# Half of the shared expert's blocks moved from the routing stage into the routed experts' stage

### Which function is being tuned?

```python
xn = layernorm(x)                                   # 16 x 1024 tokens of 256 numbers, float32
s = attention(xn)                                   # 16 heads, causal, rope
# mixture of experts on the same xn
shared = (silu(xn @ Wg) * (xn @ Wu)) @ Wd * sigmoid(xn @ shared_gate_w)   # Wg, Wu: 256 x 512, Wd: 512 x 256
probs = softmax(xn @ gate_w)                        # 64 experts
w, idx = top_k(probs, 8); w /= w.sum()
# each expert: its first 128 tokens only
routed = sum over the chosen experts of w * ((silu(xn @ Eg) * (xn @ Eu)) @ Ed)   # Eg, Eu: 256 x 128, Ed: 128 x 256
out = x + s * silu(routed + shared)
```

### What does the change do?

`feed_forward` becomes `route_tokens` and goes through pairs of blocks. It still normalises, transposes and routes both blocks, but runs the shared expert's products for the first block of a pair only. For the second it stores zeros in `y_dram` and keeps its sigmoid gate in SBUF (`gates`). The shared weights and the identity stay in SBUF over both stages. `experts` loads the transposed tokens of the odd blocks back, and TensorE runs a quarter of a block's gate/up products (`shared_up`) and a quarter of its down products (`shared_down`) in each expert's step; two blocks' gate/up and one block's down products go ahead of the first expert. The last 8 steps have no gate/up pieces and the last 4 no down pieces. Its result goes to `y_odd`. The PSUM tiles of the routed experts become single, to make room. In `attention`, two accumulating transfers a batch, issued by GpSimd, add `y_odd` to the loaded odd blocks before the gate's Silu.

```diff
-def feed_forward(nc, x, gate_w, ...)
+def route_tokens(nc, x, gate_w, ..., w_gu, w_down, gates, ident, waited, ...)
...
+                    sp.dma_start(y_b[i * 2 + 1], zeros[:, :, :]).then_inc(zeros_out, 16)
...
+            # VectorE, one pair
+                def work(i, first, last):
+                    choose(i, 0, first)
+                    gated(i, 0, first)
+                    pick(i, 0, first)
+                    if not last:
+                        moments(i + 1, 0, False)
+                    gated(i, 1, first)
+                    if not last:
+                        moments(i + 1, 1, False)
+                    choose(i, 1, first)
+                    if not last:
+                        normalise(i + 1, 0, False)
+                    gated(i, 2, first)
+                    weigh(i, 0, first)
+                    pick(i, 1, first)
+                    if not last:
+                        normalise(i + 1, 1, False)
+                    gated(i, 3, first)
+                    count(i, 0, first)
+                    weigh(i, 1, first)
+                    count(i, 1, first)
...
+            # ScalarE, one pair
+                def work(i, first, last):
+                    weights(i, 0, first)
+                    gate(i, 0, first)
+                    gate(i, 1, first)
+                    weights(i, 1, first)
+                    gate(i, 2, first)
+                    gate(i, 3, first)
+                    if not last:
+                        turned(i + 1, 0, False)
+                        turned(i + 1, 1, False)
...
+            # TensorE, one pair
+                def work(i, first, last):
+                    route(i, 0, first)
+                    up(i, 0, first)
+                    up(i, 1, first)
+                    route(i, 1, first)
+                    up(i, 2, first)
+                    up(i, 3, first)
+                    if not last:
+                        turn(i + 1, 0, False)
+                    tally(i, 0, first)
+                    if not last:
+                        turn(i + 1, 1, False)
+                    tally(i, 1, first)
+                    down(i, first, last)
...
 def experts(...)
-        ps_t = psum("ps_t", [P, 2, 512])
-        ps_gu = psum("e_ps_gu", [P, 2, 512])
-        ps_y = psum("ps_y", [P, 2, 512])
+        ps_t = psum("ps_t", [P, 512])
+        ps_gu = psum("e_ps_gu", [P, 512])
+        ps_y = psum("ps_y", [P, 512])
+        ps_f = psum("ps_f", [P, 2, 2, 512])
+        ps_d = psum("ps_d", [P, 512])
...
+            # TensorE
+                def shared_up(p, m, j, par, early):
+                    if not (early and p < 2):
+                        pe.wait_ge(f_act_done, p - 1)
+                    if j == 0:
+                        pe.wait_ge(f_in[par], (m - par) * 8 + 16)
+                    for k in range(2):
+                        for c in range(DC):
+                            f = k * IS + j * P
+                            last = pe.matmul(ps_f[:, j % 2, k, :], w_gu_s[:, c, f:f + P], f_xnT[:, par, c, :],
+                                             start=(c == 0), stop=(c == DC - 1))
+                    last.then_inc(f_gu_done, 1)
+
+                def shared_down(m, t, par, first):
+                    if t == 0:
+                        pe.wait_ge(f_act_done, (m + 1) * NJ)
+                    if not (first and t == 0):
+                        pe.wait_ge(f_y_done, m * BT + t)
+                    for j in range(NJ):
+                        last = pe.matmul(ps_d[:, (t % 2) * D:(t % 2 + 1) * D], f_act[:, par, j, t * P:(t + 1) * P],
+                                         w_down_s[:, j, :], start=(j == 0), stop=(j == NJ - 1))
+                    last.then_inc(f_down_done, 1)
+
+                def work(e, r, i, early, late):
+                    # transposes of xw, then:
+                    if not late:
+                        p, j, par = shared_piece(e, r)
+                        shared_up(p, i * 2 + (AHEAD_BLOCKS + r // NJ), j, par, False)
+                    # the expert's own gate/up, then:
+                    if not late or r < NJ:
+                        m = i * 2 + (AHEAD_BLOCKS - 1 + r // NJ)
+                        shared_down(m, r % NJ, (AHEAD_BLOCKS - 1 + r // NJ) % 2, False)
+                    # the expert's own down
+
+                for p in range(F0):
+                    shared_up(p, p // NJ, p % NJ, p // NJ % 2, True)
+                    if p >= NJ:
+                        shared_down(0, p % NJ, 0, True)
+                per_expert(pe, work)
...
+            # VectorE
+                for p in range(F0):
+                    gated(p, p // NJ, p % NJ, p // NJ % 2, True)
+                    if p in (2, 4):
+                        find_tiles((p - 2) // 2)
                 find_tokens(0)
...
 def attention(...)
+                        if g == 3:
+                            for j in range(2):
+                                pool.wait_ge(xd_in[j + 2], (b + 1) * 32)
+                                pool.sem_inc(waited, 1)
+                                pool.dma_start(y_d[:, j + 2], y_odd[bass.ds(b * BLK + j * 2 * P, 2 * P)]
+                                               .rearrange("(t p) d -> p t d", p=P), accum_op=ALU.add).then_inc(odd_in, 16)
...
+                        if j == 2:
+                            act.wait_ge(odd_in, (b + 1) * 32)
                         act.activation(gate[:, j], y_d[:, j], ACT.Silu).then_inc(gate_done, 1)
```

More of the change, by code:

```diff
@@ L132, in feed_forward, with per_pair @@
         table_b = table_dram.rearrange("(n t p) e -> n p t e", t=BT, p=P)
[L134 to L146, removed]
+        def per_pair(engine, step):
+            step(0, True, False)
+            with engine.Fori(1, PAIRS - 1) as i:
+                step(i, False, False)
+            step(PAIRS - 1, False, True)
         with nc.Block() as block:
@@ L159, in _ @@
                 sp.dma_start(w_down[:, :, :], shared_down_w.rearrange("(c p) f -> p c f", p=P)).then_inc(weights_in, 16)
[L161 to L172, removed]
+                sp.wait_ge(setup, 3)
+                def work(i, first, last):
+                    for u in range(2):
+                        n = i * 2 + u
+                        sp.wait_ge(xn_done, (n + 1) * BT)
+                        if not last:
+                            sp.dma_start(x_t[:, u], x_b[n + 2]).then_inc(x_in[u], 16)
+                        sp.dma_start(table_b[n, :, :, 0:D], xn[:, u]).then_inc(xn_out[u], 16)
+                    sp.dma_start(y_b[i * 2 + 1], zeros[:, :, :]).then_inc(zeros_out, 16)
+                per_pair(sp, work)
                 for u in range(2):
-                    sp.wait_ge(xn_out[u], 16 * (NBLK // 2))
+                    sp.wait_ge(xn_out[u], 16 * PAIRS)
+                sp.wait_ge(zeros_out, 16 * PAIRS)
             @block.gpsimd
@@ L187, in invert, with save @@
                     pool.tensor_tensor(rstd[:, u], var_eps[:, u], neg_half[:, :], ALU.pow).then_inc(rstd_done, 1)
-                def finish(n, u, i, early, last):
-                    if not last:
-                        invert(*following(n, u, i))
+                def save(n, u):
                     pool.wait_ge(wts_done, n + 1)
@@ L225, in turned, with weights @@
                     act_e.dma_start(xnT_dram[n], xnT[:, u]).then_inc(xnT_out[u], 16)
-                def work(n, u, i, early, last):
-                    if not early:
+                def weights(i, u, first):
+                    n = i * 2 + u
+                    if not first:
                         act_e.wait_ge(picked_done, n - 1)
@@ L244, in work, with gate @@
-                    if not early:
-                        act_e.wait_ge(y_out[u], i * 16)
-                    act_e.wait_ge(gate_done, n + 1)
+                def gate(i, j, first):
+                    if not (first and j < 2):
+                        act_e.wait_ge(act_done, i * NJ + (j - 1))
+                    act_e.wait_ge(gu_done, i * NJ + (j + 1))
+                    act_e.activation(silu[:, j % 2, :], ps_gu[:, j % 2, 0, :], ACT.Silu).then_inc(silu_done, 1)
+                def work(i, first, last):
[5 more added lines that the diff above has]
+                    gate(i, 3, first)
+                    if not last:
+                        turned(i + 1, 0, False)
+                        turned(i + 1, 1, False)
+                    if not first:
+                        act_e.wait_ge(y_out, i * 16)
+                    act_e.wait_ge(gate_done, i * 2 + 1)
@@ L247, in work @@
                     for t in range(BT):
                         if t % 2 == 0:
[L249 to L253, removed]
+                            act_e.wait_ge(down_done, i * BT + (t + 2))
@@ L261, in _, with moments @@
                 dve.memset(base[:, :], 0.0).then_inc(base_done, 1)
-                def moments(n, u, i, early):
+                def moments(i, u, first):
+                    n = i * 2 + u
                     dve.wait_ge(x_in[u], i * 16 + 16)
```

(200 more changed lines are left out.)

294 lines of the change are left out of this document (136 added, 158 removed).

### Where does the old version spend its time?

One profiled execution on the slowest core, in us unless ns is written; L12 is line 12 of the kernel. 1 busy time (PEld: TensorE's weight loads), 2 busy tenths in 40 slices (PEclk: granted clock), 3 DMA queues, 4 the chain that ended last, 5 costly groups with the idle time before them and its releaser, 6 DMA issues.

```text
span 4165.4 us, 79245 instructions
## 1 busy us (share of the span) xinstructions
PE 3571.0 (86%) x22400; PEld 1846.2 (44%) x22400; DVE 2544.2 (61%) x5861; ACT 1999.9 (48%) x4384; POOL 1604.4 (39%) x1991
## 2 busy tenths in 40 slices
PE   8999999945546999899898898989889898898997
PEld 5555555533322444444444344444444444344443
DVE  3444444432215777677777777777677777677775
ACT  2333333311102656565565655656565565555665
POOL 1111111146645444444454444444443443444431
PEclk9999999967767999999999999999999999999999
DMA  3222222246642232232223222232222222222221
GB/s 111 91 91 91 91 88 88 81 144 147 150 89 66 51 84 65 61 73 57 77 55 80 69 62 74 54 80 65 63 70 56 80 52 79 69 61 73 55 72 45
DMA packets 273933, 323.59 MB, mean 78 GB/s; under 512 B 81520, under 2 KB 198000, under 8 KB 273280
## 3 DMA queue, kind: packets, MB, share of 16 engines
q1 hardware_dynamic: 214112, 219.98, 19.0%
q0 software_dynamic: 54816, 81.91, 8.8%
q10 hardware_dynamic: 4608, 16.78, 1.0%
HBM read 115.44 MB, written 83.92 MB: 48 GB/s over the span
## 4 chain that ended last, share of the span: by engine, by line
PE 48%; DVE 9%; issue 7%; ACT 5%; SPq 1%; ACTq 0%; DVEq 0%; POOL 0%; DMA 0%; POOLq 0%
PE ps_o L1310 14%; PE ps_m L1278 11%; PE ps_s L1297 10%; PE ps_x L1252 5%; DVE mx L1143 5%; ACT probs L1088 3%; PE ps_m L1281 2%; PE ps_s L1300 2%; PE ps_x L1324 2%; PE ps_x L1266 2%; DVE s_d L1184 1%; DVE mx L1148 1%; ACT gate L1062 1%; DVE s_d L1188 1%; ACT L1062 0%
## 5 line engine op out<-in xcount | busy, mean ns | idle before, releaser
L1143 DVE TENSOR_REDUCE mx<-ps_m 128x1 f32<-128x512 f32 (+3 forms) x3072 | 1551.3, 551 | 680.2 <-PE ps_m L1281 464.7
L1088 ACT ACTIVATE probs<-ps_s 128x512 f32<-128x512 f32 (+3 forms) x3072 | 1302.2, 494 | 642.5 <-PE ps_s L1300 467.6
L1297 PE MATMUL ps_s<-qs,ks 99*128 99x512 bf16 (+3 forms) x3072 | 892.4, 337 | 159.8 <-ACT probs L1088 113.9
L1278 PE MATMUL ps_m<-ks,qs 96*128 96x512 bf16 (+3 forms) x3072 | 933.5, 335 | 34.3 <-DVE mx L1143 25.3
L1310 PE MATMUL ps_o<-probs,v 128*32 128x512 f32 (+3 forms) x6144 | 666.4, 506 | 0.1
L1297 PEld LDWEIGHTS ps_s<-qs,ks 99*128 99x128 bf16 x3072 | 287.7, 99 | 653.2 <-ACT probs L1088 381.0
L1278 PEld LDWEIGHTS ps_m<-ks,qs 96*128 96x128 bf16 x3072 | 297.2, 99 | 543.7 <-DVE mx L1143 378.2
L388 PE MATMUL ps_gu<-xnT,w_gu 128*128 128x512 f32 x1024 | 453.9, 599 | 10.9 <-DVE act L314 10.9
L1281 PE MATMUL ps_m<-mask_qk,ident_bf 128*128 128x128 bf16 x2048 | 449.9, 224 | 0.0
L1300 PE MATMUL ps_s<-mask_kq,ident_bf 128*128 128x128 bf16 x2048 | 425.0, 222 | 0.0
L990 POOL DMA_DIRECT2D oT<-o_norm x512 | 244.3, 485 | 271.8 <-DVE o_norm L1176 252.2
(11 more groups left out here) (111 smaller groups left out, 3921.6 us busy)
## 6 DMA issues: line engine op xcount, KB each, us to landing
qs<-part SPq DMA_DIRECT2D x1280, 32.0 KB, 2.0
ks<-part SPq DMA_DIRECT2D x1280, 32.0 KB, 2.0
x_t<-in_L_attn_x_dram SPq DMA_DIRECT2D x32, 512.0 KB, 4.2
table_dram<-xn SPq DMA_DIRECT2D x32, 512.0 KB, 3.0
xnT_dram<-xnT ACTq DMA_DIRECT2D x32, 512.0 KB, 2.8
y_dram<-y_t POOLq DMA_DIRECT2D x32, 512.0 KB, 3.4
e_w_gu<-fn_expert_gate_up_w_dram SPq DMA_DIRECT2D x64, 256.0 KB, 2.9
xT<-xnT_dram SPq DMA_DIRECT2D x32, 512.0 KB, 3.9
```

What stands on the lines that cost most here:

```text
L1088: act.activation(probs[:, u % 2, h, 0:w], ps_s[:, (u * GH + h) % NBUF, 0:w], ACT.Exp, scale=HD ** -0.5).then_inc(p_done, 1)
L1143: dve.tensor_reduce(mx[:, kh, h, qt:qt + 1], ps_m[:, c % NBUF, 0:w], AX_X, ALU.max).then_inc(mx_done, 1)
L1278: last = pe.matmul(ps_m[:, c % NBUF, 0:w], qs[g][0:NT, h, qt * P:(qt + 1) * P], ks[g][0:NT, h, kh * HALF:kh * HALF + w], start=True, stop= ...
L1297: last = pe.matmul(ps_s[:, (u * GH + h) % NBUF, 0:w], ks[g][0:NT + NPART, h, kt * P:(kt + 1) * P], qs[g][0:NT + NPART, h, q0:q0 + w], star ...
```

### What were the times without the change?

| what | value |
|---|---|
| time, median of 3 runs | 4169.98 us (4159.58 to 4170.26) |
| span of the profiled execution | 4165.4 us |
| TensorE (PE) busy | 3571.0 us, 86% |
| VectorE (DVE) busy | 2544.2 us, 61% |
| ScalarE (ACT) busy | 1999.9 us, 48% |
| GpSimd (POOL) busy | 1604.4 us, 39% |

### What happened to the run time?

Change in run time: -5.4%.

The changed kernel takes 3939.31 us (median; 3936.53 to 3942.73) against 4165.02 us of the kernel before in the same measurement: ratio 0.9461, 95% interval 0.9447 to 0.9474.

A forecast was written before the change was run, and what follows sets the result against it. TensorE bounds stage one, GpSimd's gathers and scatters the experts' stage, where TensorE becomes the limit. 4170 - 265 + 165 + 5 = 4075 us, leaning lower: predicted 4065 us, 4005 to 4125 us in 8 of 10 cases.

The forecast's parts named there:

- the length of the experts' stage with the pieces: Experts' stage: 56 steps at 7.5 us and 8 at about 5 us make 460 us against 295, 165 us lost.
- The pair in the routing stage: Stage one: a pair of blocks takes 36 us against 53, VectorE's chain showing; 265 us given back, not 341.
- The experts' stage before: Experts' stage of the old kernel: 295 us, paced by GpSimd's gathers and scatters and their landing, 4.6 us an expert.
- The step: Experts' stage: own work about 1.8 us at full clock plus pieces of 3.55 and 1.8 us; 7.5 us with hand-offs.
- The attention stage: Attention: two accumulating transfers a batch, ahead of a gate that comes late in the batch; 5 us allowed.
- The set-up of the experts' stage: Before the experts: 36 us of products done ahead fit into 70 us of mostly idle TensorE; set-up may shrink.
- The strongest way to a slower kernel: Experts' stage: single PSUM buffers, clock near 0.7, step 12 us, total about 4300 us; slower by over 0.3% given 0.08.

### Why was the prediction wrong?

The main cause of the 226 us: 341 us of TensorE work left a stage in which TensorE was busy for 279 of 300 us, and went to a stage in which TensorE was not the limit. The routing stage became 318 us shorter (859.7 to 541.6 us). The experts' stage, which had gone at the pace of its scatters, one every 5.0 us, took the work in for 86 us more between its first and last scatter (402.1 against 315.7 us) and 15 us more of set-up. With the moved products taken out of the experts' stage its scatters came back to 317.5 us.

The mechanism was foreseen: routing bound by TensorE, experts bound by the scatters, TensorE becoming the limit there with its clock back at full, the products done ahead lying in the set-up. What failed are sizes. The profiled executions differ by 231 us, where the terms added up to 95: the routing stage gave back 53 us more than was put down, the experts' stage lost 79 us less, the attention stage came out 19.5 us better, and the set-up, put at nothing, lost 15 us. The two largest steps that failed are the length of the experts' stage with the pieces (460 us forecast, 402 measured) and that of a pair in the routing stage (36 us, 32.9 measured).

**The pair in the routing stage (forecast 36 us, 265 us given back; measured 32.9 us, 318 us).** The chain of VectorE's selection, Exp, moments and normalisation does show, as was said, but it leaves TensorE waiting only 3.07 us a pair, where the forecast left 8 beside 28 us of work. The stage before was also taken as 845 us; its last store is issued at 859.7 us, which is 15 of the 53 us. That the chain shows so little is the work of the order by pairs. With the odd blocks' products moved but the blocks still in the old order, TensorE waited 11.1 us a pair for the normalised tokens, the granted clock fell to 0.82, the stage took 708.7 us, and the kernel 4108 us, only 1.3% under the kernel before. So 151 us came from the removal alone and 167 only with the new order. Whether the pair order gains anything without the move was not run; with TensorE busy 93% of that stage before, it could not have gained more than the remaining 7%, some 60 us.

The Trainium skill, "TensorE: Matmul & The Clock Gate", Part 1, says of the clock that "the default state is throttled, and activity releases the throttle". The trace agrees: after the 11.1 us wait eight transposes took 1.97 us, and 1.04 us where TensorE had been busy just before.

**The experts' stage before (taken as 295 us; 315.7 us).** The stretch was read from TensorE's activity, which ends while the scatters still lag: the last product was at 1213 us, the last scatter at 1232.5 us. A stage bound by one engine's chain has to be cut at that chain's first and last link. This is 21 us of the 79 us by which the forecast of +165 was too high. By the same reading an expert was put at 4.6 us; its scatters went one every 5.0 us.

**The step (forecast 7.5 us, measured 6.70 us).** In 56 of the 64 steps an expert's own products stand beside the pieces, a quarter of a block's gate/up and of its down products. The own work was put at 1.8 us and is 1.54, the pieces at 5.35 and are 5.16 (3.43 + 1.73), and 0.3 us of hand-offs do not exist: TensorE was busy for 373 of 373 us. Over 56 steps this is some 45 us. The other 13 us: the first 55 gaps between scatters average 6.62 us, 364 us where 56 steps of 7.5 made 420, and the last eight take 38 us where 40 were put down. No wait shows because the pieces cover the waits of the expert's own chain. With the gate/up pieces alone TensorE stood 0.84 us in each step for the activation, and first to last scatter took 365.9 us; with the down pieces alone it took 317.8 us, no more than with none. A piece costs only what it adds to the longer of two things, the chain of scatters at 5.0 us and TensorE's sequence with its uncovered waits. This is also why the price of a microsecond moved is not constant: none for the 103 us of down pieces by themselves, and with the gate/up pieces already there the same pieces cost 402.1 - 365.9 = 36 us.

The Trainium skill, "DMA: Bandwidth & Descriptors", in the section on the anatomy of one DMA, says of a transfer's fixed cost that it is "dominated by completion latency, not setup latency". The chain of scatters agrees as far as it goes: at the end of the experts' stage of the kernel before, with nothing else to issue, GpSimd issued each for 1.55 us and then waited about 3 us for it to land. These 3 us also hold the movement of the data, 128 rows of 1 KB, which no run separates.

**The attention stage (forecast +5 us, measured -14.5 us).** The two accumulating transfers a batch show no cost beyond the spread that the stage has anyway; no run left them out. The 14.5 us the other way are not explained: with the same attention program the stage took 2819.6 us in the changed kernel, 2816.6 with the down pieces alone, 2818.8 with the gate/up pieces alone, 2831.2 with the routing stage in the old order and 2869.2 with no pieces, and 2834.1 in the kernel before. This part of the gain, 6% of it, is left open.

**The set-up of the experts' stage (forecast 0, measured +15 us).** It was said to hide the 36 us of products done ahead, and the forecast was even lowered by 10 us because it might shrink. It hid most of them, but grew from 57.1 to 72.3 us, and fell back to 57.1 us when the pieces and their loads were left out. This term missed to the other side.

The strongest way to a slower kernel was a step of 12 us through single PSUM tiles at a clock near 0.7. Neither came: with the single tiles and no pieces the scatters took 5.04 us each against 5.01 with double tiles, and with the pieces the clock was 0.99.

### What carries over to other kernels?

Work taken from a stage that one engine bounds, and given to a stage where that engine waits for something else, is paid only as far as it makes that engine's sequence, uncovered waits included, longer than the chain that set the pace; pieces put into the waits can be free. The stage that gives the work up needs a new order too, or the chain that the work had hidden takes back half of the gain: here 167 of 318 us. Cut a stage at the first and last link of the chain that bounds it, and compare variants by that stretch, not by the total.

### What did the runs show of the hardware beside this?

The attention stage of the kernel without pieces was 50 us longer than that of the changed kernel, with the same instructions in its loop: 13 pauses of TensorE, about 2.1 us each, at one line (27.8 us in all), that nothing in the profile released, and a granted clock of 0.96 to 0.97 against 0.97 to 0.98 from 175 to 2800 us into the stage. The cause was not looked for; it sets how far a total can be trusted when other code ahead of a loop changes.

In the changed kernel's routing stage the wait before the second transposes of a pair was 3.06 to 3.10 us in all 14 pairs from 67 to 498 us. In 8 of them the eight transposes behind it took 1.97 us, the same slow figure as behind 11.11 us in the kernel with the old order. In the other 6 they took 1.09 us, as at full clock; in 5 of these the slow figures came with the next matmuls (three of the count took 0.44 to 0.53 us against 0.33), and in one pair not at all:

```profile
168.25 1.09 PE L391 MATMUL ps_td<-ident,xn 128*128 128x128 f32 x8 [3.07 <-DVE xn L276]
...
170.05 0.53 PE L424 MATMUL ps_cum<-ones,chosen 128*64 128x128 bf16 x3
```

So the same wait was followed by either of the engine's two clocks (1.2 and 2.4 GHz). The slow matmuls behind these waits go with the granted clock of 0.93 in this stage, against 1.00 before.
